# Last feed-forward part in four pieces of two chunks: first product, dequantising, taps, SiLU and transposes

## The diff under test

The eight chunks of the last feed-forward part are taken as four pieces of two, in the order (4, 5), (0, 1), (6, 7), (2, 3), and each piece has a PSUM bank of its own: bank 1 and bank 0 of `pair1`, banks 2 and 3 of `sc`. The first product signals after each piece; VectorE dequantises a piece as it comes; ScalarE's begin of the convolution and TensorE's taps wait for the piece they need. VectorE's two tap operations and ScalarE's SiLU of chunks 4 to 7 go by pieces of two. The transposes fill one bank with chunks 4, 5, 0, 1 and the other with 2, 3, 6, 7, the second in two steps, and the dummy products around them go from 3 and 4 to none ahead and 1 and 1 between. The dequantising scale `adeq` is computed behind `a_q` instead of ahead of its last two steps, in both feed-forward parts.

```diff
@@ -88,6 +88,8 @@
 PLAIN = 2
 EARLY_USES = 10
 DVE_PLACED = 6
+LAST_PIECES = ((4, 5), (0, 1), (6, 7), (2, 3))
+TURNED = ((4, 5, 0, 1), (2, 3, 6, 7))
 POWER_AFTER = {("heads", 4): 0, ("heads", 6): 1, ("tails", 9): 2, ("tails", 12): 3}
 
 
@@ -312,6 +314,7 @@
         aT_copied = sem("aT_copied")
         g1_ready = sem("g1_ready")
         g1_copied = sem("g1_copied")
+        adeq_ready = sem("adeq_ready")
         hid_ready = sem("hid_ready")
         dequant_ready = sem("dequant_ready")
         taps_ready = sem("taps_ready")
@@ -433,6 +436,11 @@
 
         def cols_pair(b, j):
             return pair1[:, j, 2 * L:4 * L].rearrange("p (g l) -> p g l", g=2) if b < OWN - 1 else sc[:, 2 * j:2 * j + 2, L:2 * L]
+
+        def piece_bank(piece):
+
+            k = LAST_PIECES.index(piece)
+            return (pair1[:, 1, :], pair1[:, 0, :], sc[:, 2, :], sc[:, 3, :])[k][:, 0:2 * L]
 
         def place(queue, engine, n):
 
@@ -792,6 +800,7 @@
                     mm = pe.transpose(aT_ps[:, c * L:(c + 1) * L], a_q[:, c * 128:(c + 1) * 128], ident_b[:, :])
                 mm.then_inc(aT_ready, 1)
 
+                pe.wait_ge(adeq_ready, f + 1)
                 pe.transpose(one1[:, 256:256 + L], adeq[:, 0:1].to_broadcast([128, 128]), ident[:, :]).then_inc(g1_ready, 1)
 
             def ff_hidden(f):
@@ -803,11 +812,22 @@
                     if c % 4 == 3:
                         mm.then_inc(hid_ready, 1)
 
+            def ff_hidden_pieces(f):
+
+                pe.wait_ge(aT_copied, f + 1)
+                for piece in LAST_PIECES:
+                    for c in piece:
+                        for k in range(KC):
+                            mm = pe.matmul(piece_bank(piece)[:, (c % 2) * L:(c % 2 + 1) * L], w1_q[:, k, c * 128:(c + 1) * 128],
+                                           aT[:, k, :], start=(k == 0), stop=(k == KC - 1))
+                    mm.then_inc(hid_ready, 1)
+
             def ff_conv(f):
 
                 pe.wait_ge(taps_ready, 1)
-                pe.wait_ge(dequant_ready, 2 * f + 1)
                 for c in range(HC // 2):
+                    if c % 2 == 0:
+                        pe.wait_ge(dequant_ready, 2 * f + LAST_PIECES.index((c, c + 1)) + 1)
                     for k in range(3):
                         mm = pe.matmul(sc[:, c, 0:L], taps[:, c, k, :], hid[:, c, k:k + L], start=(k == 0), stop=(k == 2))
                     mm.then_inc(taps_done, 1)
@@ -818,13 +838,15 @@
                     mm = pe.transpose(one2[:, half * L:(half + 1) * L], pmax[:, half, :], ident[:, :])
                 mm.then_inc(pmaxT_ready, 1)
 
-            def ff_turn(f, half):
-
-                pe.wait_ge(dequant_ready, 2 * f + half + 1)
-                pe.wait_ge(silu_ready, 2 * f + half + 1)
-                for c in range(4):
-                    mm = pe.transpose(pair1[:, half, c * L:(c + 1) * L], act[:, 4 * half + c, :], ident[:, :])
-                mm.then_inc(silu_turned, 1)
+            def ff_turn(f, part, first, last):
+
+                if part == 0 and first == 0:
+                    pe.wait_ge(dequant_ready, 2 * f + len(LAST_PIECES))
+                pe.wait_ge(silu_ready, 2 * f + part + (last > 2) * part + 1)
+                for at in range(first, last):
+                    mm = pe.transpose(pair1[:, part, at * L:(at + 1) * L], act[:, TURNED[part][at], :], ident[:, :])
+                if last == 4:
+                    mm.then_inc(silu_turned, 1)
 
             def ff_rows(f):
                 pe.wait_ge(s2_ready, f + 1)
@@ -874,12 +896,13 @@
             ff_out(f - 1)
             keep_clock(7)
             ff_inputs(f)
-            ff_hidden(f)
+            ff_hidden_pieces(f)
             ff_conv(f)
-            keep_clock(3, one1)
-            ff_turn(f, 0)
-            keep_clock(4, one1)
-            ff_turn(f, 1)
+            ff_turn(f, 0, 0, 4)
+            keep_clock(1, one1)
+            ff_turn(f, 1, 0, 2)
+            keep_clock(1, one1)
+            ff_turn(f, 1, 2, 4)
             keep_clock(6, one1)
             ff_rows(f)
             keep_clock(6, one1)
@@ -1001,12 +1024,18 @@
                 a = act[:, 4 * half:4 * half + 4, :]
                 act_e.activation(a, a, ACT.Silu).then_inc(silu_ready, 1)
 
-            def ff_silu_taps():
-
-                for c in range(HC // 2):
+            def ff_silu_taps(two):
+
+                for c in two:
                     act_e.wait_ge(taps_done, c + 1)
                     ins = act_e.activation(act[:, c, :], sc[:, c, 0:L], ACT.Silu, bias=cb_sb[:, c:c + 1])
-                ins.then_inc(silu_ready, 1)
+                return ins
+
+            def ff_silu_two(f, piece):
+
+                act_e.wait_ge(conv_ready, 2 * f + piece + 1)
+                a = act[:, HC // 2 + 2 * piece:HC // 2 + 2 * piece + 2, :]
+                act_e.activation(a, a, ACT.Silu).then_inc(silu_ready, 1)
 
             def ff_rows(f):
                 act_e.wait_ge(s2row_ready, f + 1)
@@ -1035,13 +1064,14 @@
             f = OWN - 1
             ff_inputs(f)
             act_e.wait_ge(cw_loaded, 32)
-            act_e.wait_ge(dequant_ready, 2 * f + 2)
             for c in range(HC // 2, HC):
+                if c % 2 == 0:
+                    act_e.wait_ge(dequant_ready, 2 * f + LAST_PIECES.index((c, c + 1)) + 1)
                 act_e.activation(act[:, c, :], hid[:, c, 1:L + 1], ACT.Identity, scale=cw_sb[:, c, 1:2], bias=cb_sb[:, c:c + 1]).then_inc(conv_begun, 1)
-            ff_silu_taps()
-            act_e.wait_ge(conv_ready, 2 * f + 1)
-            a = act[:, HC // 2:HC, :]
-            act_e.activation(a, a, ACT.Silu).then_inc(silu_ready, 1)
+            ff_silu_taps((0, 1))
+            ff_silu_two(f, 0)
+            ff_silu_taps((2, 3)).then_inc(silu_ready, 1)
+            ff_silu_two(f, 1)
 
         @block.vector
         def _(dve):
@@ -1393,15 +1423,15 @@
                 step(dve.tensor_scalar(afac[:, :], ainv[:, 0:1], rs, 127.0, ALU.mult, ALU.mult))
                 done()
                 step(dve.tensor_scalar(xh2[:, :], xh2[:, :], afac[:, 0:1], 127.0, ALU.mult, ALU.min))
-                ff_undo(0)
                 done()
                 step(dve.tensor_scalar(xh2[:, :], xh2[:, :], -128.0, MAGIC, ALU.max, ALU.add))
                 done()
                 dve.tensor_scalar(a_q[:, :], xh2[:, :], MAGIC, None, ALU.subtract).then_inc(a_ready, 1)
-
-            def ff_undo(k):
-
-                step(dve.tensor_scalar(adeq[:, k:k + 1], aclip[:, k:k + 1], 1.0 / 127.0, wmean[:, k:k + 1], ALU.mult, ALU.mult))
+                dve.tensor_scalar(adeq[:, 0:1], aclip[:, 0:1], 1.0 / 127.0, wmean[:, 0:1], ALU.mult, ALU.mult).then_inc(adeq_ready, 1)
+
+            def ff_undo():
+
+                step(dve.tensor_scalar(adeq[:, 1:2], aclip[:, 1:2], 1.0 / 127.0, wmean[:, 1:2], ALU.mult, ALU.mult))
 
             def ff_dequant(f, half):
                 dve.wait_ge(hid_ready, 2 * f + half + 1)
@@ -1440,7 +1470,7 @@
                 step(dve.tensor_scalar(aclip[:, 1:2], amax2[:, :], 1e-5, None, ALU.max))
                 done()
                 dve.reciprocal(ainv[:, 1:2], aclip[:, 1:2]).then_inc(s2_ready, 1)
-                ff_undo(1)
+                ff_undo()
 
             def ff_scaled(f, half):
                 a = act[:, 4 * half:4 * half + 4, :]
@@ -1538,14 +1568,28 @@
             ff_norm(f)
             ff_round(f)
             ff_out(f - 1)
-            ff_dequant(f, 0)
-            ff_dequant(f, 1)
-            for c in range(HC // 2, HC):
-                dve.wait_ge(conv_begun, c - HC // 2 + 1)
-                ins = dve.scalar_tensor_tensor(out=act[:, c, :], in0=hid[:, c, 0:L], scalar=cw_sb[:, c, 0:1], in1=act[:, c, :],
-                                               op0=ALU.mult, op1=ALU.add)
-            step(ins)
-            ff_conv(f, 2, 1)
+            dve.wait_ge(g1_copied, f + 1)
+            for k, piece in enumerate(LAST_PIECES):
+                c = piece[0]
+                dve.wait_ge(hid_ready, 2 * f + k + 1)
+                dve.tensor_tensor(hid[:, c:c + 2, 1:L + 1], piece_bank(piece).rearrange("p (c l) -> p c l", c=2),
+                                  rowsc[:, 0, :].unsqueeze(1).to_broadcast([128, 2, L]), ALU.mult).then_inc(dequant_ready, 1)
+            for piece in range(2):
+                two = (HC // 2 + 2 * piece, HC // 2 + 2 * piece + 1)
+                for c in two:
+                    dve.wait_ge(conv_begun, c - HC // 2 + 1)
+                    if c == HC // 2:
+                        dve.wait_ge(dequant_ready, 2 * f + 1)
+                    if c == HC // 2 + 2:
+                        dve.wait_ge(dequant_ready, 2 * f + 3)
+                    ins = dve.scalar_tensor_tensor(out=act[:, c, :], in0=hid[:, c, 0:L], scalar=cw_sb[:, c, 0:1], in1=act[:, c, :],
+                                                   op0=ALU.mult, op1=ALU.add)
+                step(ins)
+                done()
+                for c in two:
```

(3 more changed lines are left out.)

## What the kernel has to compute

```python
def act_quant(x):
    scale = 127.0 / jnp.clip(jnp.max(jnp.abs(x), axis=-1, keepdims=True), 1e-05)
    return jnp.clip(jnp.round(x * scale), -128, 127) / scale
...
h = bit_linear(x, w1)                                  # 256 -> 1024
h = depthwise_conv1d(h.transpose(0, 2, 1), conv_w, conv_b)   # 3 taps, padding 1
h = h.transpose(0, 2, 1)
h = jax.nn.silu(h)
return bit_linear(h, w2)                               # 1024 -> 256
...
h = h + _L0_ffn_ref(_layernorm(h, axis=-1), L0_ffn_w1, L0_ffn_conv_w, L0_ffn_conv_b, L0_ffn_w2)
```

## Baseline

| quantity | value |
| --- | --- |
| time, median of 3 runs | 267.66 us (266.07 to 268.36) |
| time of the profiled execution | 268.17 us |
| span of its slowest core (core 7) | 266.4 us |
| spans of its 8 cores | 259.6 to 266.4 us |
| TensorE matmul busy | 247.1 us (93%) |
| VectorE busy | 197.5 us (74%) |
| ScalarE busy | 170.7 us (64%) |
| mean granted TensorE clock, core 7 | 0.984 |
| mean granted TensorE clock, core 0 | 1.000 |

### Profiler output for the unedited kernel

One profiled execution on the slowest core, in us unless ns is written; L12 is line 12 of the kernel. 1 busy time (PEld: TensorE's weight loads), 2 busy tenths in 40 slices (PEclk: granted clock), 3 DMA queues, 4 the chain that ended last, 5 costly groups with the idle time before them and its releaser, 6 DMA issues.

```text
span 266.4 us, 6422 instructions; the slowest of 8 cores (259.6 to 266.4 us)
## 1 busy us (share of the span) xinstructions
PE 247.1 (93%) x2449; PEld 210.8 (79%) x2449; DVE 197.5 (74%) x442; ACT 170.7 (64%) x659; POOL 60.6 (23%) x79
## 2 busy tenths in 40 slices
PE   8759798999999999999999999999999999999694
PEld 8648586778777787777777799999988999976592
DVE  6624788777889787886888587999852869868655
ACT  3011465878897968989998866666655666753230
POOL 6737785787101010116400000000000000000000
PEclk9999979999999999999999999999999999999888
DMA  3012200000000000000000620000000000000000
GB/s 80 4 41 46 65 3 5 3 3 5 4 0 2 4 0 4 0 2 1 2 2 0 234 86 2 0 2 0 2 0 2 2 1 2 0 2 2 21 0 20
DMA packets 5118, 4.38 MB, mean 16 GB/s; under 512 B 1980, under 2 KB 4832, under 8 KB 5088
## 3 DMA queue, kind: packets, MB, share of 16 engines
q1 hardware_dynamic: 3808, 3.83, 4.9%
q0 software_dynamic: 1280, 0.15, 0.5%
HBM read 6.19 MB, written 0.26 MB: 24 GB/s over the span
## 4 chain that ended last, share of the span: by engine, by line
PE 75%; ACT 9%; DVE 8%; issue 6%; DMA 1%; ACTq 0%; DVEq 0%
PE sc L752 13%; PE sc L746 13%; PE sc L645 10%; ACT e_buf L926 6%; PE pair L592 5%; PE one L656 5%; PE pair L615 3%; PE pair L686 2%; PE sc L764 2%; PE pair L764 2%; PE sc L812 2%; PE one L573 2%; PE pair L589 1%; PE sc L589 1%; PE pair L612 1%
## 5 line engine op out<-in xcount | busy, mean ns | idle before, releaser
L926 ACT ACTIVATE e_buf<-sc,nmax 128x128 f32<-128x128 f32 x224 | 79.1, 412 | 4.1 <-DVE nmax L1175 4.0
L926 ACT ACTIVATION_READ_ACCUMULATOR e_buf<-sc,nmax 128x1 f32 x224 | 56.5, 253 | 0.0
L1175 DVE TENSOR_REDUCE nmax<-sc 128x8 f32<-128x1024 f32 x32 | 39.0, 1219 | 4.2 <-PE sc L645 3.6
L645 PE MATMUL sc<-qk_space 32*128 32x256 f32 x256 | 36.6, 401 | 2.6 <-ACT e_buf L926 1.6
L752 PE MATMUL sc<-space,e_buf 128*128 128x128 f32 x320 | 38.5, 276 | 0.2 <-DVE space L1332 0.2
L746 PE MATMUL sc<-E 128*128 128x128 f32 x320 | 38.2, 276 | 0.1
L746 PEld LDWEIGHTS sc<-E 128*128 128x128 f32 x320 | 36.8, 192 | 0.5 <-DVE E L1301 0.3
L752 PEld LDWEIGHTS sc<-space,e_buf 128*128 128x128 f32 x320 | 36.9, 192 | 0.4 <-DVE space L1332 0.4
L986 ACT ACTIVATE E<-sc 128x512 f32<-128x512 f32 x40 | 23.9, 597 | 16.0 <-PE sc L752 15.9
L1332 DVE SCALAR_TENSOR_TENSOR space<-E,e_buf 128x512 f32<-128x512 f32 x40 | 27.4, 689 | 7.9 <-ACT e_buf L982 7.7
L982 ACT ACTIVATE e_buf<-sc 128x512 f32<-128x512 f32 x40 | 23.9, 597 | 13.5 <-PE sc L746 13.5
(11 more groups left out here) (216 smaller groups left out, 398.9 us busy)
## 6 DMA issues: line engine op xcount, KB each, us to landing
qk_space<-in_w SPq DMA_DIRECT2D x2, 1024.0 KB, 7.9
E<-in_wcat SPq DMA_DIRECT2D x1, 512.0 KB
space<-in_head_emb,idx_head POOLq DMA_INDIRECT x16, 3.5
tails<-in_tail_emb,idx_tail POOLq DMA_INDIRECT x16, 2.3
E<-in_wk SPq DMA_DIRECT2D x1, 256.0 KB, 2.8
E<-in_wq SPq DMA_DIRECT2D x1, 256.0 KB
E<-in_wv SPq DMA_DIRECT2D x1, 256.0 KB
out<-y_out SPq DMA_DIRECT2D x2, 128.0 KB, 1.7
```

The costliest lines, as they stand in the source:

```text
L645: mm = pe.matmul(sc[:, j, t * 2 * L:(t + 1) * 2 * L], qT[p % 3][r, t, i * L:(i + 1) * L], kT[p % 3][r, t, :, i * L:(i + 1) * L], start=Tru ...
L926: ins = act_e.activation(e[:, h, :], sc[:, j, o:o + L], ACT.Exp, bias=nmax[:, at % 2, h:h + 1], accum_out=rsum[:, at % 2, h:h + 1])
L1175: dve.tensor_reduce(nmax[:, at % 2, :], sc[:, 2 * u:2 * u + 2, :].rearrange("p j (i l) -> p (j i) l", i=4), AX.X, ALU.max, negate=True).th ...
```

## Expected

The last 18 us were taken as a serial chain through PE, DVE and ACT with no engine full. Gains of 0.14, about 0.2 and 1.25 us sum to 1.6, from 267.66 to 266.1 us, range 264.4 to 267.7.

## On the chip

The kernel now needs 0.71% less time.

The changed kernel takes 265.83 us as a median of 21 runs, the kernel before 268.08 us in 21 runs beside them; the ratio is 0.9929 with a 95% interval of 0.9907 to 0.9950, about 1.9 us (1.3 to 2.5) less. It is faster by 0.7%. The ratio and the difference are taken over the fast executions alone, without those in which one die was over 1% slower than the other at a lower clock or whose time lay over 1.5% above the fastest, so they are not the quotient and the difference of the two medians.

A forecast was written before the change was run, and what follows sets the result against it.

The forecast's parts named there:

- Behind the taps: Last tap to end of second maximum: ready transposes, then two maxima back to back, 2.0 instead of 3.23 us, gaining 1.25.
- The first dummies: Dummy products on PE between last tap and first four transposes, listed as 0.67 us of the path.
- Scale and pieces: Ahead of the taps: scale product moved behind quantised input, 0.14 us; taps needing 256 dequantised columns, not 512, about 0.2 us.
- The sum: All gains in the last feed-forward together: 1.6 us, from 267.66 to 266.1 us, or 0.6%.
- The clock as the way to the other side: PE's remaining transposes and last product at half speed, about 1.5 us more; with extra hand-overs 268.3 us; no separate chance.

## Looking back

### Why the prediction was right, and where its terms were off

The prediction was 266.1 us, in a range of 264.4 to 267.7; measured were 265.83 us, 0.7% less than before.

**The main cause.** The dummy products and the old order of the chunks held up the transposes behind the last tap together, and the change took both away. From the last tap to the end of the second maximum the time fell from 3.23 to 2.06 us on all 8 cores. That is 1.17 of the 1.38 us by which the last part, from the statistics of its layer norm to the last output operation, got shorter on cores whose taps ran at the full clock (2.92 us; on the others, mostly at half of it, they took 4.28 to 4.55 us).

In the old order the first transposes needed the SiLU of the very last tap, and the second group the SiLU of four chunks at once; dummy products stood ahead of both. In the new order chunks 4, 5, 0 and 1 are finished when the last tap ends, so their transposes follow it at once, and the two maxima run 0.2 us apart. TensorE kept the order of its queue: with the old dummies put back into the changed kernel, transposes whose input was ready at 249.56 us began only at 250.68, behind the dummies.

Both sides of the change are needed. With the dummy products alone taken out of the kernel before, the stretch was 3.00 us at full clock, since PE then waited for SiLU (2.50 us on cores whose taps ran slowed, which gave DVE and SiLU time), and the kernel's time could not be told from before (ratio 0.9986, 0.9950 to 1.0021). With the old dummies put back into the changed kernel it was 3.16 us, and the ratio 0.9985 (0.9952 to 1.0018). With only the old order of the transposes put back it was 2.79 us, so that step alone gives up 0.73 us.

**Behind the taps, forecast 1.25 us.** The prediction had transposes of ready chunks follow the last tap at once, and two maxima behind them back to back. Measured 1.17. The way was as forecast, one group of transposes and two maxima. The two maxima came 0.2 us apart rather than back to back, because of the single dummies between the transposes: without any dummies the stretch is 1.93 us.

**The first dummies, 0.67 us on the chain.** The prediction listed the dummy products between the last tap and the first transposes beside the work, as time that PE spends. With them taken out of the kernel before, its first transposes still began 0.55 us behind the last tap. They filled a wait for the last tap's SiLU. The chain of waits showed only the dummies, and they hid the wait beneath them. The sum held because the new order removes that wait too.

**Scale and pieces, forecast 0.14 and 0.2 us.** The prediction took the small scale operation off the path, and let the taps start on the first two pieces. The quantised input came 0.12 us earlier, as the move of the small scale operation says. The pieces gave only 0.09 us instead of 0.2: the first one starts 0.16 us sooner, but two operations of 256 columns took 0.76 us where one of 512 took 0.70. The taps so began 0.21 us earlier and not 0.34. This was the mis-sized term; the taps themselves cost the same, as forecast.

**The sum.** 1.6 us were forecast; the last part is 1.38 us shorter at full clock, 1.45 us between the two slowest cores. The measured times say 1.9 us, 1.3 to 2.5, which holds all of these. What the rest up to 1.9 is, if it is anything, stays open. The scale operation was moved in the first sequence's feed-forward too, which no run did alone, but the profiles show no gain ahead of the last part: on the mean of 8 cores it began at 242.10 and 242.11 us in two profiles with the old place of the scale and at 241.77 to 242.21 us in four with the new one. That the median came within 0.3 us of the forecast is in part luck: the gain in the last part was over-estimated by 0.2 us, the gain in the times was 0.3 us more than forecast, and the kernel before, in the runs beside, had a median 0.42 us above the one that the forecast started from.

**The clock as the way to the other side.** The prediction's strongest rival was that with fewer dummy products PE would run its remaining work at half clock, and that more hand-overs of small VectorE operations would add to it. Neither came. Behind the taps the granted clock was 1.00 after the change, and on a core with taps at full clock the last of the small VectorE operations ended at 247.76, just ahead of the last tap (247.82). With all dummies behind the taps taken out of the changed kernel, the clock fell to 0.50, the last four products took 1.04 us instead of 0.61, and the end came 0.42 us later on every core, counted from the second maximum; so the risk was real, and the dummies left in place were enough. The Trainium skill, page "TensorE: Matmul & The Clock Gate", section "Part 1: The HAM clock gate", describes a gate with a half-rate and a full-rate state that follows how busy the engine has lately been. The 0.50 and 1.00 of these windows, 1.2 and 2.4 GHz, and the fall where the dummies are missing agree.

### What to carry to other kernels

When a chain of waits shows filler work (here the dummy products) ahead of a step, look for the wait beneath it: taking out the filler gains only the part that no dependency covers, and removing the dependency gains only what the filler leaves free, so do both together. Order a stage so that what is finished first is used first behind the last producer; here taking that order back gave up 0.73 of 1.17 us. The order rests on the finer pieces, which let chunks 4 and 5 finish early; the pieces were not undone by themselves. Fillers that hold a clock belong where the engine would be idle anyway, and a profile without them tells whether they are needed.

### What the runs showed that was not expected

The taps, the same 24 records on every core, took 2.92 us on some cores and 4.28 to 4.55 us on others within one execution, at 1.00 and mostly 0.50 of the clock; PE had been busy half of the time or less ahead of them on both kinds of core: in the changed kernel, 0.73 us of the window from 242.0 to 243.5 on a core that was slowed and 0.45 us of it on one that was not. That was so on 5 of 16 core profiles with the old first product and on 9 of 32 with the new one, so these few profiles show no effect of the change on it. It costs up to 1.6 us, more than the 1.38 us by which the change shortened the last part, and what decides which cores it hits was not tried.

Two effects did not add up: on a core at full clock, taking out the dummies alone brought 0.23 us, the pieces with their new order alone 0.07 us, and the whole change 1.17 us.
